# DRAM rows of adj^T and of the user side start at multiples of 256 bytes

## The chip, the cores and the metric

The kernel runs on all 8 cores of one Trainium2 chip, each with its share of the output rows and with no traffic between cores. The metric is the device time in microseconds of the slowest core. One profiled execution per kernel shows what each engine and each DMA queue did.

## The reference

```python
# x: 10000 x 128, adj: 10000 x 10000, item_feat: 10000 x 128
h = item_feat @ W_item.T + b_item
b = x @ W_user.T + b_user
x = x + relu(adj @ h + b)
out = (x - mean(x)) / sqrt(var(x) + 1e-5)      # over the 128 features
```

All tensors are float32. The work is nearly all in `adj @ h`: 10000 x 10000 x 128.

## The kernel before

Each core takes 1250 of the 10000 rows (users), so it reads 50 MB of adj once, plus all items. The host stores the core's part of adj transposed and cut into chunks in the order of use. A chunk holds one or two blocks of 128 items (the very first has 16), one item per partition, and for each item the user columns. In DRAM a chunk is one contiguous piece, partition after partition. So a source row, what one partition gets in one load, has 10000 bytes (two blocks of 1250 words), 5000 bytes (one block), or, in the tail, 3984, 3968 or 2048 bytes (two blocks of 498, 496 or 256 users). Rows touch each other.

Work goes by groups of four blocks (21 groups). For each group TensorE first computes h of the group (`h_of`, line 323), VectorE adds the bias (line 454), and ScalarE and VectorE split h into two parts in a rounded format (lines 401 and 462), h_hi and h_lo. The adj chunk is split in the same manner, in units of one block: ScalarE rounds it to adj_hi (line 412), VectorE subtracts to get adj_lo (line 470). TensorE then adds three products for each unit, h_lo adj_hi, h_hi adj_hi and h_hi adj_lo, over three ranges of users (498, 496, 256) to three accumulators (line 344): 9 matmuls a unit. The last four groups, the tail, are loaded once for each range of users, so that the end of one range (residual, centring, squares, normalising, lines 478, 365, 418, 491) lies beside the matmuls of the next.

All loads and stores are issued by SyncE (SP) on one queue. `load_chunk` (line 266) writes into a ring `raw` of 20000 words in each partition; it waits until VectorE has read what stood there (`lo_ready`), and at most 8 loads are open. `load_items` (line 254) brings items in rows of 4096 bytes for two groups at once; these rows lie at multiples of 4096 bytes from the tensor's start except in the first pieces. The user side, x^T with W_user^T and b_user, comes in one load of 128 rows of 5516 bytes (line 279).

Of the kernel before, what the change touches and what calls it, by code (L numbers as in the profile page):

```python
# [28 lines left out]
P = 128  # L29
N = 10000  # L30
D = 128
EPS = 1e-5
ROWS = N // CORES
# [30 lines left out]
Unit = namedtuple("Unit", "chunk group b0 blocks first_row rows parts words")  # L64


def lay_out():

    plan = [(g, 0, ROWS) for g in range(BODY)]
    plan += [(g, first, rows) for first, rows in RANGES for g in range(BODY, len(GROUPS))]  # L70
    chunks, units, at = [], [], 0
    for g, first, rows in plan:
        _, blocks, parts = GROUPS[g]
        step = 1 if g < ONE_BEFORE or ONE_FROM <= g < BODY else CHUNK_BLOCKS
        for c0 in range(0, blocks, step):
            n = min(step, blocks - c0)
            unit_blocks = BODY_UNIT if g < BODY else TAIL_UNIT
            for b in range(c0, c0 + n, unit_blocks):
                m = min(unit_blocks, c0 + n - b)
                units.append(Unit(len(chunks), g, b, m, first, rows, parts, m * rows))  # L80
            chunks.append(Chunk(g, c0, n, first, rows, parts, n * rows, at))
            at += parts * n * rows
    return chunks, units


def ring(sizes, capacity):
# [8 lines left out]
    return places, overwritten  # L95


CHUNKS, UNITS = lay_out()
GROUP_UNITS = [[u for u, unit in enumerate(UNITS) if unit.group == g] for g in range(len(GROUPS))]
TAIL_UNITS = [u for u, unit in enumerate(UNITS) if unit.group >= BODY]  # L100
LAST_UNIT = [max(u for u in TAIL_UNITS if UNITS[u].first_row == first) for first, _ in RANGES]
# [7 lines left out]
LOADS = 8  # L109
# [30 lines left out]
def group_words(g):  # L140

    _, blocks, parts = GROUPS[g]
    return blocks * parts
# [21 lines left out]
def build(nc, adj_t, item_t, item_consts, user_consts, out):  # L165
    ctx = ExitStack()
    with ctx:
        def sb(name, shape, dtype=FP32):
            return ctx.enter_context(nc.sbuf_tensor(name, shape, dtype))
# [4 lines left out]
        def sem(name):  # L174
            return ctx.enter_context(nc.semaphore(name))
# [12 lines left out]
        user_side = sb("user_side", [P, ROWS + D + 1])  # L188
# [21 lines left out]
        user_side_loaded = sem("user_side_loaded")  # L210
        item_loaded = [sem(f"item_loaded{i}") for i in range(ITEM_SLOTS)]
        raw_loaded = [sem(f"raw_loaded{i}") for i in range(LOADS)]
# [31 lines left out]
        @block.sync  # L244
        def _(sp):
            def load_items(i):

                if i >= ITEM_SLOTS:
                    first, n = ITEM_PIECES[i - ITEM_SLOTS]
                    sp.wait_ge(h_product, first + n)  # L250
                first, n = ITEM_PIECES[i]
                words = sum(group_words(g) for g in range(first, first + n))
                at = P * sum(group_words(g) for g in range(first))
                sp.dma_start(items[:, i % ITEM_SLOTS, 0:words],
                             item_t[at:at + P * words].rearrange("(p w) -> p w", p=P)
                             ).then_inc(item_loaded[i % ITEM_SLOTS], 16)

            def load_chunk(c):
                chunk = CHUNKS[c]


                before = max(RAW_BEFORE[c], c - LOADS)
                if before >= 0:
                    sp.wait_ge(lo_ready, LAST_UNIT_OF_CHUNK[before] + 1)
                src = adj_t[chunk.at:chunk.at + chunk.parts * chunk.words]
                sp.dma_start(raw[0:chunk.parts, RAW_AT[c]:RAW_AT[c] + chunk.words],  # L266
                             src.rearrange("(p w) -> p w", p=chunk.parts)).then_inc(raw_loaded[c % LOADS], 16)

            sp.dma_start(item_side[:, :], item_consts).then_inc(item_side_loaded, 16)
            load_items(0)  # L270
            loaded = 1
            for c in range(len(CHUNKS)):

                while loaded < len(ITEM_PIECES) and ITEM_PIECES[loaded][0] <= CHUNKS[c].group + H_AHEAD and c > ITEMS_AFTER:
                    load_items(loaded)
                    loaded += 1
                load_chunk(c)
                if c == X_LOAD_AFTER:
                    sp.dma_start(user_side[:, :], user_consts).then_inc(user_side_loaded, 16)  # L279

            stores = 0
            for s, (first, rows) in enumerate(RANGES):

                sp.wait_ge(o_ready, s + 1)
                whole = rows // P
                sp.dma_start(out[first:first + whole * P, :].rearrange("(q p) d -> p q d", p=P),
                             o[:, s, 0:whole, :]).then_inc(out_stored, 16)
                stores += 1
                if rows % P:
                    sp.dma_start(out[first + whole * P:first + rows, :], o[0:rows % P, s, whole, :]  # L290
                                 ).then_inc(out_stored, 16)
                    stores += 1

            sp.wait_ge(out_stored, 16 * stores)
# [13 lines left out]
        def _(pe):  # L308
            started = [False] * len(RANGES)

            def h_of(g):

                _, blocks, parts = GROUPS[g]
                i = PIECE_OF_GROUP[g]
                first = sum(group_words(f) for f in range(ITEM_PIECES[i][0], g))

                pe.wait_ge(item_loaded[i % ITEM_SLOTS], 16 * (i // ITEM_SLOTS + 1))

                if g >= 2:
                    pe.wait_ge(h_sum_ready, g - 1)  # L320
                for b in range(blocks):
                    at = first + b * parts
                    last = nc.tensor.matmul(ps_h[g % 2][0:parts, b, :], items[:, i % ITEM_SLOTS, at:at + parts],  # L323
                                            w_item_t, start=True, stop=True)
                last.then_inc(h_product, 1)
# [66 lines left out]
        def _(act):  # L392
            def h_split(g):

                _, blocks, parts = GROUPS[g]

                act.wait_ge(h_sum_ready, g + 1)

                if g >= H_SLOTS:
                    act.wait_ge(unit_used, GROUP_UNITS[g - H_SLOTS][-1] + 1)  # L400
                nc.scalar.copy(h_hi[0:parts, g % H_SLOTS, 0:blocks, :], h_sum[0:parts, g % H_SUM_SLOTS, 0:blocks, :]  # L401
                               ).then_inc(h_hi_ready, 1)
# [42 lines left out]
        def _(dve):  # L445
            def h_add(g):

                _, blocks, parts = GROUPS[g]
                dve.wait_ge(h_product, g + 1)

                if g >= H_SUM_SLOTS:
                    dve.wait_ge(h_lo_ready, g - H_SUM_SLOTS + 1)
                bias = b_item_row[0:parts, :].rearrange("p (o d) -> p o d", o=1).to_broadcast([parts, blocks, D])
                nc.vector.tensor_tensor(h_sum[0:parts, g % H_SUM_SLOTS, 0:blocks, :], ps_h[g % 2][0:parts, 0:blocks, :],  # L454
                                        bias, ALU.add).then_inc(h_sum_ready, 1)
# [70 lines left out]

def lay_out_adj(adj_rows):

    flat = np.empty(N * ROWS, adj_rows.dtype)
    for c in CHUNKS:  # L530
        first = (GROUPS[c.group][0] + c.b0) * P
        part = adj_rows[c.first_row:c.first_row + c.rows, first:first + c.blocks * c.parts]
        part = part.reshape(c.rows, c.blocks, c.parts).transpose(2, 1, 0)
        flat[c.at:c.at + c.parts * c.words] = part.ravel()
    return flat


# [30 lines left out]
```

## Time and profile before

| | |
|---|---|
| time, median of 3 runs | 186.7 us (186.36 to 187.09) |
| span of the profiled execution, slowest core (core 2) | 186.1 us (time around the span, from the median: 0.6 us) |
| spans of the 8 cores | 184.3 to 186.1 us |
| TensorE busy (matmuls) | 170.5 us, 92% |
| VectorE busy | 141.9 us, 76% |
| ScalarE busy | 112.5 us, 60% |
| DMA: moved, mean rate | 56.75 MB, 305 GB/s |
| DMA's share of the chain that ended last | 59% |

The time of the profiled execution is its span, from the first to the last instruction; what lies around it isn't in the trace, and the 0.6 us are the difference to the median of the runs. Matmuls are pipelined, so a busy TensorE isn't at its peak. The DMA share is the mean busy share of the core's 16 DMA engines.

### The profile page before, as it was taken

The page shows a single profiled execution, that of the slowest core. Times are in us where ns is not written, and L with a number is a line of the kernel's source. Part 1 is how long each engine was busy: PE and PEld are TensorE (multiplying, and loading weights), DVE is VectorE, ACT ScalarE, POOL GpSimd, SP SyncE. Part 2 cuts the span into 40 slices and gives each one's busy share as a digit, 9 for nine tenths or more (in the row PEclk, how much of TensorE's full clock was granted, in tenths as well). Part 3 has the DMA queues.
Part 4 walks back from the last instruction along what each step waited for, and adds up shares of the span by engine and source line. Part 5 has one row for each costly group of instructions (what it writes and reads, how often), then busy time and mean ns, then how long its engine had stood idle before and what let it go on. Part 6 is the DMA issues. An engine that isn't in the chain of part 4 may idle for free.

```text
span 186.1 us, 2431 instructions; the slowest of 8 cores (184.3 to 186.1 us)
## 1 busy us (share of the span) xinstructions
PE 170.5 (92%) x903; PEld 142.9 (77%) x903; DVE 141.9 (76%) x145; ACT 112.5 (60%) x135; POOL 1.1 (1%) x8
## 2 busy tenths in 40 slices
PE   7508999999999999999999989999999999999961
PEld 2408878888888888888878868888888776777951
DVE  0262776897978978898599868898988877979941
ACT  3131696666646754776566567767676757689441
POOL 2000000000000000000000000000000000000000
PEclk9855889999999999999999999999999999999995
DMA  5999999999999999999999999999999999998702
GB/s 96 279 314 335 342 329 317 345 331 340 328 341 315 338 361 325 324 333 341 329 340 334 334 333 336 322 329 335 331 332 321 339 326 327 340 326 254 190 5 83
DMA packets 12163, 56.75 MB, mean 305 GB/s; under 512 B 1286, under 2 KB 2664, under 8 KB 9080
## 3 DMA queue, kind: packets, MB, share of 16 engines
q1 hardware_dynamic: 12152, 56.60, 92.3%
q8 instruction: 7, 0.11, 0.3%
q14 instruction: 4, 0.03, 0.0%
HBM read 55.96 MB, written 0.64 MB: 304 GB/s over the span
## 4 chain that ended last, share of the span: by engine, by line
DMA 59%; PE 21%; DVE 11%; ACT 6%; SPq 1%; issue 1%; ACTq 0%
DMA raw<-adj_t 53%; PE acc L344 15%; DVE adj_lo L470 9%; DMA items<-item_t 6%; PE ps_h L323 5%; ACT adj_hi L412 3%; ACT squares L418 1%; PE acc L356 1%; DVE o L491 1%; SPq L266 1%; ACT std L423 1%; PE ps_y L365 0%; DVE h_sum L454 0%; DVE rstd L486 0%; SPq L279 0%
## 5 line engine op out<-in xcount | busy, mean ns | idle before, releaser
L470 DVE TENSOR_TENSOR adj_lo<-raw,adj_hi 128x1250 fp32r<-128x1250 f32 (+4 forms) x87 | 113.8, 1337 | 17.3 <-ACT adj_hi L412 16.9
L412 ACT CAST adj_hi<-raw 128x1250 fp32r<-128x1250 f32 (+4 forms) x87 | 96.2, 1140 | 46.7 <-DMA raw<-adj_t 46.5
L344 PE MATMUL acc<-adj_hi,h_lo 128*128 128x496 f32 (+3 forms) x237 | 61.7, 363 | 1.3 <-ACT adj_hi L412 1.1
L344 PE MATMUL acc<-adj_lo,h_hi 128*128 128x496 f32 (+3 forms) x237 | 61.3, 362 | 0.1
L344 PE MATMUL acc<-adj_hi,h_hi 128*128 128x496 f32 (+3 forms) x237 | 59.7, 355 | 0.0
L344 PEld LDWEIGHTS acc<-adj_lo,h_hi 128*128 128x128 f32 (+1 forms) x237 | 39.6, 191 | 9.4 <-DVE adj_lo L470 4.0
L344 PEld LDWEIGHTS acc<-adj_hi,h_lo 128*128 128x128 f32 (+1 forms) x237 | 39.9, 192 | 8.0 <-issue 2.7
L344 PEld LDWEIGHTS acc<-adj_hi,h_hi 128*128 128x128 f32 (+1 forms) x237 | 40.2, 191 | 6.0
L323 PE MATMUL ps_h<-item_side,items 128*128 128x128 f32 (+1 forms) x158 | 23.4, 297 | 7.2 <-DMA items<-item_t 7.2
L323 PEld LDWEIGHTS ps_h<-item_side,items 128*128 128x128 f32 (+1 forms) x158 | 21.4, 208 | 9.4 <-DMA items<-item_t 5.5
L454 DVE TENSOR_TENSOR h_sum<-ps_h,item_side 128x512 f32<-128x512 f32 (+2 forms) x21 | 13.8, 655 | 17.3 <-PE ps_h L323 17.3
L401 ACT CAST h_hi<-h_sum 128x512 fp32r<-128x512 f32 (+2 forms) x21 | 12.4, 592 | 20.8 <-DVE h_sum L454 20.8
L462 DVE TENSOR_TENSOR h_lo<-h_sum,h_hi 128x512 fp32r<-128x512 f32 (+2 forms) x21 | 13.8, 655 | 2.9 <-ACT h_hi L401 2.9
L372 PE MATMUL ps_y<-warm 128*128 128x512 bf16 x8 | 3.5, 625 | 1.2 <-DVE warm L494 1.2
L365 PE MATMUL ps_y<-centre,y 128*128 128x128 f32 (+2 forms) x20 | 2.9, 281 | 1.9 <-DVE y L478 1.9
L365 PEld LDWEIGHTS ps_y<-centre,y 128*128 128x128 f32 (+2 forms) x20 | 2.4, 188 | 2.5 <-issue 2.5
L418 ACT ACTIVATE squares<-ps_y 128x128 f32<-128x128 f32 (+2 forms) x10 | 2.6, 274 | 2.3 <-PE ps_y L365 2.3
L372 PEld LDWEIGHTS ps_y<-warm 128*128 128x128 bf16 x8 | 1.0, 142 | 2.8 <-issue 1.6
L486 DVE RECIPROCAL rstd<-std 128x3 f32<-128x3 f32 (+3 forms) x5 | 0.6, 158 | 3.1 <-ACT std L423 3.1
L356 PE MATMUL acc<-user_side,w_user_res 128*128 128x498 f32 (+2 forms) x6 | 2.3, 512 | 0.0
L478 DVE SCALAR_TENSOR_TENSOR y<-acc,user_side 128x498 f32<-128x498 f32 (+2 forms) x3 | 1.9, 647 | 0.3 <-PE acc L344 0.3
L418 ACT ACTIVATION_READ_ACCUMULATOR squares<-ps_y 128x1 f32 (+2 forms) x10 | 2.0, 202 | 0.0
(16 smaller groups left out, 7.8 us busy)
## 6 DMA issues: line engine op xcount, KB each, us to landing
raw<-adj_t SPq DMA_DIRECT2D x24, 1250.0 KB, 24.5
raw<-adj_t SPq DMA_DIRECT2D x14, 625.0 KB, 14.0
items<-item_t SPq DMA_DIRECT2D x8, 512.0 KB, 21.1
raw<-adj_t SPq DMA_DIRECT2D x8, 498.0 KB, 11.7
raw<-adj_t SPq DMA_DIRECT2D x8, 496.0 KB, 9.6
raw<-adj_t SPq DMA_DIRECT2D x8, 256.0 KB, 6.0
user_side<-user_consts SPq DMA_DIRECT2D x1, 689.5 KB, 8.9
items<-item_t SPq DMA_DIRECT2D x2, 256.0 KB, 12.3
```

The source lines that it names most:

```text
L323: last = nc.tensor.matmul(ps_h[g % 2][0:parts, b, :], items[:, i % ITEM_SLOTS, at:at + parts], w_item_t, start=True, stop=True)
L344: last = nc.tensor.matmul(acc[s][:, 0:rows], weights[0:unit.parts, h_slot, unit.b0 + b, :], moving[0:unit.parts, at:at + rows], start=not ...
L356: nc.tensor.matmul(acc[s][:, 0:rows], w_user_res[:, :], x_t[:, first:first + rows], start=False, stop=False)
L365: last = nc.tensor.matmul(ps_y[s][0:n, q // P, :], y[:, at:at + n], centre[:, :], start=True, stop=True)
L372: nc.tensor.matmul(ps_y[0][:, :, :], warm[:, 0:P], warm[:, :], start=True, stop=True)
L401: nc.scalar.copy(h_hi[0:parts, g % H_SLOTS, 0:blocks, :], h_sum[0:parts, g % H_SUM_SLOTS, 0:blocks, :]).then_inc(h_hi_ready, 1)
L412: nc.scalar.copy(split_of(adj_hi, u), raw_of(unit)).then_inc(hi_ready, 1)
L418: last = nc.scalar.activation(squares[0:n, q // P, :], ps_y[s][0:n, q // P, :], ACT.Square, accum_out=sum_sq[0:n, s, q // P:q // P + 1])
L454: nc.vector.tensor_tensor(h_sum[0:parts, g % H_SUM_SLOTS, 0:blocks, :], ps_h[g % 2][0:parts, 0:blocks, :], bias, ALU.add).then_inc(h_sum_r ...
L462: nc.vector.tensor_tensor(h_lo[0:parts, g % H_SLOTS, 0:blocks, :], h_sum[0:parts, g % H_SUM_SLOTS, 0:blocks, :], h_hi[0:parts, g % H_SLOTS ...
L470: nc.vector.tensor_tensor(split_of(adj_lo, u), raw_of(UNITS[u]), split_of(adj_hi, u).bitcast(FP32), ALU.subtract).then_inc(lo_ready, 1)
L478: nc.vector.scalar_tensor_tensor(out=y[:, first:first + rows], in0=acc[s][:, 0:rows], scalar=b_user_col, in1=x_t[:, first:first + rows], o ...
```

## The change

The host puts every source row of a chunk at a multiple of 64 words (256 bytes) from the start of the tensor and fills the gap behind it with zeros. The kernel's loads take the same words of each row as before, and step over the gap. The same is done for the user side: 1379 words a row become a pitch of 1408. Pitches of adj^T become 1280 words for 1250, 2560 for 2500, 1024 for 996 and for 992, and 512 stays 512. The order of instructions on each engine, their shapes at the on-chip end, their waits and the places in `raw` are as before. Items, the item side and the output aren't touched.

```diff
+LINE = 64
+def pitch_of(words):
+    return -(-words // LINE) * LINE
...
             chunks.append(Chunk(g, c0, n, first, rows, parts, n * rows, at))
-            at += parts * n * rows
-    return chunks, units
+            at += parts * pitch_of(n * rows)
+    return chunks, units, at
...
-                src = adj_t[chunk.at:chunk.at + chunk.parts * chunk.words]
+                src = adj_t[chunk.at:chunk.at + chunk.parts * pitch_of(chunk.words)]
                 sp.dma_start(raw[0:chunk.parts, RAW_AT[c]:RAW_AT[c] + chunk.words],
-                             src.rearrange("(p w) -> p w", p=chunk.parts)).then_inc(raw_loaded[c % LOADS], 16)
+                             src.rearrange("(p w) -> p w", p=chunk.parts)[:, 0:chunk.words]).then_inc(raw_loaded[c % LOADS], 16)
...
-                    sp.dma_start(user_side[:, :], user_consts).then_inc(user_side_loaded, 16)
+                    sp.dma_start(user_side[:, :], user_consts[:, 0:ROWS + D + 1]).then_inc(user_side_loaded, 16)
...
-    flat = np.empty(N * ROWS, adj_rows.dtype)
+    flat = np.zeros(ADJ_WORDS, adj_rows.dtype)
...
-        flat[c.at:c.at + c.parts * c.words] = part.ravel()
+        pitch = pitch_of(c.words)
+        flat[c.at:c.at + c.parts * pitch].reshape(c.parts, pitch)[:, 0:c.words] = part.reshape(c.parts, c.words)
...
-        user_consts = np.concatenate([x[rows].T, w_user.T, b_user[:, None]], axis=1)
+        user_consts = np.concatenate([x[rows].T, w_user.T, b_user[:, None],
+                                      np.zeros((P, pitch_of(ROWS + D + 1) - ROWS - D - 1), x.dtype)], axis=1)
```

## Rows read from the trace of the kernel before

**Rows 1.** Span and mean granted TensorE clock of the cores.
```profile
core 2: 186.1 us, clock 0.953
...
core 7: 184.3 us, clock 0.962
```

**Rows 2.** The page: forty slices of the span, DMA share in tenths and rate.
```profile
DMA  5999999999999999999999999999999999998702
GB/s 96 279 314 335 342 329 317 345 331 340 328 341 315 338 361 325 324 333 341 329 340 334 334 333 336 322 329 335 331 332 321 339 326 327 340 326 254 190 5 83
```

**Rows 3.** The page: DMA queue and bytes read.
```profile
q1 hardware_dynamic: 12152, 56.60, 92.3%
...
HBM read 55.96 MB, written 0.64 MB: 304 GB/s over the span
```

**Rows 4.** Chain that ended last: start us, us, what.
```profile
3.54 11.03 DMA items<-item_t
...
44.12 0.89 PE ps_h L323 x8
45.01 6.87 PE acc L344 x36
...
57.64 27.46 DMA raw<-adj_t
...
177.72 0.62 ACT adj_hi L412
```

**Rows 5.** Three stretches, cores 0 and 7: PEclk, DMA share, GB/s last.
```profile
20.00:118.00 98.00, 97.41 (x526) 81.63 (x526) 81.23 (x73) 63.01 (x60) 0.00 (x0) 1.00 0.99 333
122.00:139.00 17.00, 16.99 (x95) 14.61 (x94) 14.62 (x14) 11.34 (x11) 0.00 (x0) 1.00 0.99 331
143.00:161.00 18.00, 17.97 (x76) 12.74 (x75) 14.54 (x13) 11.92 (x13) 0.00 (x0) 1.00 0.98 329
...
20.00:118.00 98.00, 98.00 (x537) 85.83 (x536) 81.85 (x75) 62.88 (x60) 0.00 (x0) 0.96 0.99 335
122.00:139.00 17.00, 17.00 (x96) 14.78 (x95) 14.71 (x14) 11.54 (x11) 0.00 (x0) 1.00 0.98 328
143.00:161.00 18.00, 17.13 (x76) 13.33 (x75) 14.33 (x14) 12.06 (x13) 0.00 (x0) 1.00 0.99 332
```

**Rows 6.** Two short stretches, of core 7 and of core 1.
```profile
87.90:89.90 2.00, 2.00 (x12) 1.75 (x12) 2.00 (x2) 0.00 (x0) 0.00 (x0) 1.00 1.00 375
...
159.80:160.90 1.10, 0.33 (x2) 0.30 (x2) 0.40 (x1) 0.87 (x2) 0.00 (x0) 1.00 1.04 397
```

**Rows 7.** Issue of the adj loads on SP: ns min/median/max.
```profile
L266 SPq DMA_DIRECT2D raw<-adj_t x63: 327/328/680, 1.7 to 171.5; - x63
```

**Rows 8.** The page: loads of adj, KB each, us to landing.
```profile
raw<-adj_t SPq DMA_DIRECT2D x24, 1250.0 KB, 24.5
raw<-adj_t SPq DMA_DIRECT2D x14, 625.0 KB, 14.0
...
raw<-adj_t SPq DMA_DIRECT2D x8, 498.0 KB, 11.7
raw<-adj_t SPq DMA_DIRECT2D x8, 496.0 KB, 9.6
raw<-adj_t SPq DMA_DIRECT2D x8, 256.0 KB, 6.0
```

**Rows 9.** Core 2: a window without item rows, then three with them.
```profile
22.00:30.00 8.00, 8.00 (x35) 6.33 (x34) 5.26 (x7) 5.48 (x6) 0.00 (x0) 0.81 1.00 331
30.50:34.50 4.00, 4.00 (x24) 3.48 (x23) 4.00 (x4) 3.73 (x4) 0.00 (x0) 1.00 0.98 319
...
64.00:69.50 5.50, 5.50 (x34) 4.91 (x33) 4.53 (x5) 3.40 (x3) 0.00 (x0) 1.00 0.97 347
...
114.50:120.50 6.00, 6.00 (x36) 5.24 (x35) 5.07 (x6) 3.91 (x4) 0.00 (x0) 1.00 0.99 323
```

**Rows 10.** Core 2, the stretch of the 2048-byte rows.
```profile
163.00:170.00 7.00, 6.75 (x30) 5.06 (x29) 5.98 (x9) 6.35 (x16) 0.00 (x0) 1.00 0.94 308
```

More of the change, by code:

```diff
@@ L95, in ring @@
     return places, overwritten
-CHUNKS, UNITS = lay_out()
+CHUNKS, UNITS, ADJ_WORDS = lay_out()
 GROUP_UNITS = [[u for u, unit in enumerate(UNITS) if unit.group == g] for g in range(len(GROUPS))]
```

## The prediction, made before the changed kernel ran

> **What bounds the kernel now.** I first read the spans and granted clocks. The eight cores end between 184.3 and 186.1 us, and core 2 is the slowest [rows 1]. The profiled execution has a span of 186.1 us; the runs have a median of 186.7 us, so 0.6 us lie around the span, and I carry them over. Then I read the page's forty slices: from slice 2 to slice 36 the DMA digit is 9 without a break, at some 330 GB/s [rows 2]. The input queue moved 56.60 MB, and 55.96 MB were read from DRAM [rows 3]. That is exactly what the code asks for (50.0 MB adj, 5.1 MB items, the rest constants), so the counter counts requested bytes and can't show bytes fetched and thrown away.
>
> The chain of waits says which of two busy resources sets the end. Until 52.8 us it lies on TensorE: eight h matmuls (0.89 us) and 36 accumulating ones (6.87 us) per group, end to end. From 57.64 us on it is mostly transfers of adj^T, the first one 27.46 us long [rows 4]. Such a long piece is a chunk queued behind six or seven others, so its length follows the queue's rate. The last chunk lands at 177.72 us, and 8.4 us of arithmetic, statistics and stores follow, which the change doesn't touch.
>
> The rate itself: in 20 to 118 us each of the eight cores takes 333 to 335 GB/s with its 16 engines busy 0.99 of the time; that stretch has rows of 10000 bytes and item rows of 4096. In 122 to 139 us (rows of 5000 bytes) the mean of the eight is 330.6, in 143 to 161 us (3984 and 3968 bytes) 332.4 GB/s [rows 5], where the first and the last of the eight cores stand. The engines are busy, but they aren't at their own limit: for 1.1 us core 1 took 397 GB/s out of 3984- and 3968-byte rows, and for 2 us core 7 took 375 out of 10000-byte rows [rows 6]. What limits them is what the memory gives when all cores ask. In a sentence that nothing else needs: the Trainium skill, HBM Reference, section Specifications, gives a core about 358 GB/s of its pair's memory, and 334 is 93% of that.
>
> **The change, part by part.** No instruction moves, on any engine; the same 63 loads of adj^T, with the same shapes at the on-chip end, are issued in the same order with the same waits. What changes:
>
> 1. *Issue.* A load whose source rows touch each other becomes one whose rows have a pitch. The sequencer takes 327 to 328 ns for each of most of the 63 [rows 7]; the pattern keeps its two dimensions and its 128 rows, so 0. If it cost 0.1 us more each, that would lie beside a queue over 10 us deep [rows 8] and cost the end nothing.
>
> 2. *Where rows start.* Now, by the code, a 10000-byte row starts at one of 16 offsets from a multiple of 256, on average 120 bytes above it; 5000-byte rows 124; 3984-byte rows 120; 3968-byte rows 64; 2048-byte rows all 128. Times their numbers (24, 14, 8, 8 and 8 loads of 128 rows [rows 8]) that is 0.369 + 0.222 + 0.123 + 0.066 + 0.131 = 0.91 MB, and some 0.02 MB for the user side. Afterwards it is 0. If memory and engines pay for these bytes in full, the saving is 0.93 MB at 334 GB/s = 2.8 us. If they don't pay, it is 0. These are the two ends of the gain.
>
>    Which end is nearer? If the lead-in bytes were paid in full, 5000-byte rows (2.4% of them) would run 1.3% below the first stretch (1.1%, since a tenth of its bytes are item rows, aligned already): 329.7. They run at 330.6, 1.0% below. The 3984- and 3968-byte rows (about 2.4%) should be 1.3% below too, and are 0.5% below. Shorter rows have other reasons to be a little slower, as there are more of them, so this leaves anything between nothing and some two thirds. A second look is in the item windows of core 2: the six in which item rows land (about 30% of the bytes, all aligned) have a time-weighted mean of 333.2 GB/s, the six between them 331.5 [rows 9], where four of the twelve stand. Full payment wants 0.4% more, and 0.5% is there, but single windows scatter from 319 to 347, so it tells little. Against payment stand the 397 and 375 GB/s [rows 6]: misaligned rows don't cap an engine anywhere near 334. And each row is read in long runs, where a partly used first line costs the memory a part of one line out of 40. I take a tenth of the full price, 0.3 us.
>
>    The cover holds for the whole range: a group has 2 x 1.28 MB of adj and 0.26 MB of items, 2.82 MB, or 8.45 us at 334 GB/s, where TensorE needs 0.89 + 6.87 = 7.76 us [rows 4]. TensorE can follow a supply that is 8% faster, so a gain of 2.8 us (1.7%) would reach the end.
>
> 3. *The rows' pitch.* 10000 becomes 10240, 5000 becomes 5120, 3984 and 3968 become 4096 bytes; 2048 stays. adj^T grows from 50.0 to 51.2 MB in DRAM, but the gaps aren't read: cost 0 in bytes. The new pitches are round numbers, and 16 engines that walk rows at a round pitch can meet on the same part of memory. From below this costs nothing, as for the item rows (contiguous, 4096-byte pitch), which lose nothing [rows 9]. From above I take the only adj rows that have a round pitch now, the 2048-byte ones: 308 GB/s at a share of 0.94 is 328 for a full share, against 334/0.99 = 337, so 2.7% less [rows 10]. On the 48 MB with a new pitch (144 us at 334) that is 3.9 us. I take 0, since the item rows are as long as most rows here, the 2048-byte rows are short and in the tail.
>
> 4. *The start.* TensorE's first real work waits until 14.6 us for items behind 2 MB of adj^T and user rows [rows 4]. The saving there is at most 1.7% of 11 us, 0.2 us, and is contained in the 2.8.
>
> Sum: 186.1 - 0.3 + 0 + 0.6 = 186.4 us.
>
> **A rule that speaks for the edit.** The Trainium skill, DMA: Bandwidth & Descriptors, section How a descriptor splits into AXI transactions, says that a read which doesn't start at a multiple of 256 bytes begins at the boundary below and pays for the unused bytes. The peaks [rows 6] show that it does not set the rate here, and the three stretches [rows 5] neither confirm nor refute it; by the rule alone the time would be 183.9.
>
> **The rivals.**
> - *Lead-in bytes are paid* (faster). Mechanism: each row's first read fetches from the 256-byte boundary below, and the memory, the bound, delivers those bytes. For: the stretch of 5000-byte rows is 1.0% below the first, in the right order. Against: the 3984-byte stretch is 0.5% below, and short peaks are unharmed. In full it gives 186.7 - 2.8 = 183.9; it counts as faster from a third of that.
> - *Round pitch* (slower). Mechanism: at 10240- and 4096-byte pitch the engines, which start their rows together, ask the same part of memory, and wait for each other. For: the 2.7% [rows 10]. Against: item rows. It gives 186.7 + 3.9 = 190.6. It decides once the rate on those 144 us falls by 0.65% (0.93 us), to below 332 GB/s in 20 to 118 us.
> - *The change doesn't do what it says*: only row starts relative to the tensor's start are aligned. If the tensor itself starts off such a multiple, rows merely share one offset. No row shows addresses. The time would be 186.7 or a little less, which falls in the likeliest case.
>
> **How the numbers follow.** Likeliest, little or no effect: 0.52, 186.4 us, its own range 185.7 to 187.2. Lead-in bytes paid to a third or more: 0.30, 183.9 to 185.7. Round pitch hurts: 0.18, 187.7 to 190.6. The range that leaves out two in ten: down to 184.0 (nearly all of the first rival) and up to 188.6 (half of the second). Half a per cent, 0.93 us, is about what a measurement of this kernel can tell from no change. Faster 0.30, same 0.52, slower 0.18.
>
> **What would show it.** In the profile after: the rate in 20 to 118 us at 333 to 336 GB/s and the last chunk landing at 177 to 178 us (likeliest); 338 to 340 GB/s and a landing at 175 (bytes paid; if so, most in the stretch of 5000-byte rows, where it should rise by 2.4%); below 332 (round pitch). If the rate rises but the span doesn't fall, the cover by TensorE was misjudged. DRAM bytes read should stay at 55.96 MB, and packets at their number. I would be wrong if the first stretch's rate moves by more than 0.6%.

## The result, and the profile after

Twenty runs of each: 186.15 us after (185.08 to 187.16), 186.69 us before (185.9 to 187.62). The ratio is 0.9968, 95% interval 0.9952 to 0.9983: 0.3% less, by 0.54 us, small but not zero. A second comparison (below) gave 0.9956 (0.9941 to 0.9972). Both intervals exclude 1; I take 0.996, or 0.7 us. Two of the experiments' executions fell into a slower state (201.94 us of the body-only kernel, 198.12 us of the one with the power-of-two pitch), and the medians and ratios below leave them out.

One number ahead of the prediction has to be corrected first. In every run with its spans listed, the time lies 1.8 us above the longest span, not 0.6 us. So the profiled execution of before, with its span of 186.1 us [rows 1], was one of about 187.9 us, above all twenty timed ones. The span of 184.5 us below is one of 186.3 us, an ordinary one. Of the 1.6 us between the two profiles some 1.1 us are therefore not the change's. For this reason the kernel before was profiled again, as the first experiment.

Spans of the cores after, as in [rows 1]:

```profile
core 3: 184.5 us, clock 0.957
...
core 6: 182.0 us, clock 0.980
```

The page after, as in [rows 2] and [rows 3]: forty slices with DMA share and rate, the input queue, and the bytes read.

```profile
DMA  5999999999999999999999999999999999999502
GB/s 114 275 310 329 356 332 335 350 340 334 357 338 337 333 340 353 331 345 343 325 309 295 341 360 324 336 330 328 343 320 357 329 338 326 316 336 289 158 7 84
DMA packets 12163, 56.75 MB, mean 308 GB/s; under 512 B 1286, under 2 KB 2664, under 8 KB 9080
...
q1 hardware_dynamic: 12152, 56.60, 93.2%
...
HBM read 55.96 MB, written 0.64 MB: 307 GB/s over the span
```

The same bytes in the same 12152 packets, as forecast: the gaps aren't read. The chain that ended last, as in [rows 4] (start us, us, what):

```profile
45.44 6.87 PE acc L352 x36
...
76.45 6.85 PE acc L352 x36
...
89.06 28.29 DMA raw<-adj_t
...
169.95 6.19 DMA raw<-adj_t
176.16 0.62 ACT adj_hi L420
```

TensorE stays on the chain until 83 us, where before it handed over at 52.8 us. If the data come earlier in the first half, it takes longer until TensorE has used up what was loaded ahead. How much of the 30 us this is isn't shown: the kernel before, profiled again, handed over at 67.2 us. Then transfers set the end again, and the last chunk lands at 176.16 us. Behind it stand 8.3 us, as before.

The three stretches of cores 0 and 7 after, as in [rows 5] (the last three columns are TensorE's granted clock, the DMA share and GB/s):

```profile
20.00:118.00 98.00, 97.87 (x541) 85.24 (x540) 82.80 (x75) 65.19 (x63) 0.00 (x0) 0.98 1.00 338
122.00:139.00 17.00, 17.00 (x100) 15.11 (x99) 14.77 (x13) 10.86 (x10) 0.00 (x0) 1.00 1.00 326
143.00:161.00 18.00, 17.98 (x84) 13.99 (x83) 15.40 (x15) 12.39 (x13) 0.00 (x0) 1.00 1.00 326
...
20.00:118.00 98.00, 97.72 (x539) 83.94 (x539) 83.41 (x76) 64.91 (x63) 0.00 (x0) 1.00 1.00 338
122.00:139.00 17.00, 17.00 (x101) 15.17 (x100) 15.47 (x14) 11.83 (x11) 0.00 (x0) 1.00 1.01 335
143.00:161.00 18.00, 18.00 (x86) 14.51 (x85) 15.44 (x14) 12.21 (x13) 0.00 (x0) 1.00 0.99 324
```

In the stretch of 10000-byte rows the mean of the eight cores is 337.5 GB/s against 334.0 in the first profile. In the next two it is 327.3 and 328.5, against 330.6 and 332.4. So these two windows, where the lead-in bytes are the largest share, show no gain. Single windows of 17 us scatter from 320 to 335 between cores, and in the profile after the stream is 1 to 2 us further along at the same clock time, so that a window holds other bytes than before. I read no loss into them either; a count by bytes stands behind the experiments.

### The profile page after: what moved, and what is told of

Read it like the earlier page. It is cut to its first block, busy times and chain, and to the rows that moved or that the text cites. A ratio compares the mean times of both kernels' runs of the same rounds, so it can differ in the third digit from the quotient of the medians.

```text
span 184.5 us, 2431 instructions; the slowest of 8 cores (182.0 to 184.5 us)
## 1 busy us (share of the span) xinstructions
PE 169.1 (92%) x903; PEld 142.4 (77%) x903; DVE 141.7 (77%) x145; ACT 112.4 (61%) x135; POOL 1.1 (1%) x8
## 3 DMA queue, kind: packets, MB, share of 16 engines
q1 hardware_dynamic: 12152, 56.60, 93.2%
## 4 chain that ended last, share of the span: by engine, by line
DMA 44%; PE 38%; DVE 10%; ACT 5%; SPq 1%; issue 1%; ACTq 0%
DMA raw<-adj_t 38%; PE acc L352 30%; DVE adj_lo L478 8%; PE ps_h L331 6%; DMA items<-item_t 6%; ACT adj_hi L420 3%; ACT squares L426 1%; PE acc L364 1%; DVE o L499 1%; SPq L274 1%; ACT std L431 1%; PE ps_y L373 0%; DVE h_sum L462 0%; DVE rstd L494 0%; SPq L287 0%
## 5 line engine op out<-in xcount | busy, mean ns | idle before, releaser
L331 PE MATMUL ps_h<-item_side,items 128*128 128x128 f32 (+1 forms) x158 | 22.9, 293 | 8.0 <-DMA items<-item_t 8.0
L331 PEld LDWEIGHTS ps_h<-item_side,items 128*128 128x128 f32 (+1 forms) x158 | 20.9, 205 | 10.3 <-DMA items<-item_t 6.6
```

## The experiments

Each kernel was timed in five rounds beside the kernel before. All ratios below are to that one, with their 95% intervals. "The rate" is the mean over the eight cores of the stretch 20 to 118 us, of which one core's row is shown.

**The kernel before, again.** No edit.

> The kernel before, unchanged, timed against itself, and a second profile of it. If the profiled execution of before was an ordinary one, the rates come out again as 333.7 (20 to 118 us), 330.3 (122 to 139) and 331.5 GB/s (143 to 161), mean of eight cores, and the slowest span is near 186.1 us. If it was a long one, as a time around the span of 1.8 us in every run of the changed kernel suggests, the slowest span is near 184.9 us and some of the difference between the two first profiles isn't the change's. The ratio should be 1.000 within 0.003.

Measured: 186.95 us, ratio 0.9991 (0.9967 to 1.0015), slowest span 185.3 us, rate 336.3. Core 0, then the chain of the slowest core where TensorE hands over:

```profile
20.00:118.00 98.00, 96.87 (x533) 82.62 (x532) 82.17 (x75) 63.21 (x60) 0.00 (x0) 1.00 0.99 336
...
60.33 6.86 PE acc L344 x36
...
70.21 29.06 DMA raw<-adj_t
```

So a second profile of the same kernel moves the rate by 0.7%, as much as the change seems to. No single pair of profiles can carry the verdict here. Groups of them are used below.

**All rows 252 bytes above a multiple of 256**, pitch as changed:

```diff
+SHIFT = 63
...
-    chunks, units, at = [], [], 0
+    chunks, units, at = [], [], SHIFT
```

> The changed kernel with the whole of adj^T shifted by 63 words: same pitches, every row starts 252 bytes above a multiple of 256. Theory A (lead-in bytes are paid in full by the memory): 252 bytes on each of some 7950 rows are 2.0 MB, at 334 GB/s 6.0 us more than the changed kernel, so about 192 us, and the rate in 20 to 118 us falls by 2.3% to 329 GB/s. Theory B (lead-in bytes are free, the small gain comes from elsewhere, the pitch or chance): 186.2 us as the changed kernel, rate 337. Theory C (they are paid to a third): 188 us.

Measured: 188.21 us, ratio 1.0062 (1.004 to 1.0085), rate 334.4. Against the changed kernel at 0.996 that is 1.0%, 1.9 us, where full payment wants 6.0. A start 252 bytes off the grid has a price, of about a third of its bytes (the size of theory C).

```profile
20.00:118.00 98.00, 97.19 (x528) 83.32 (x527) 81.18 (x73) 63.60 (x61) 0.00 (x0) 0.98 0.99 334
```

**Only the body aligned, only the tail aligned.** The first gives rows of 1250 words and more their pitch, the second only the shorter ones (whose first chunk is also moved up to a multiple of 256).

```diff
-    return -(-words // LINE) * LINE
+    return -(-words // LINE) * LINE if words >= 1250 else words
```

> Only rows of 10000, 5000 and the user side start at multiples of 256; the tail's rows of 3984 and 3968 bytes touch each other as before. Theory A' (the tail's round pitch of 4096 bytes costs what the body gains): faster than the changed kernel by about 0.5 to 1 us, so 185.3 us. Theory B' (start alignment helps everywhere alike or nowhere): 186.2 to 186.4 us, as the changed kernel or a little slower.

> Only rows of 3984, 3968 and 2048 bytes start at multiples of 256, the body is as before. Theory A' (the 4096-byte pitch costs): 187 us or more, slower than before by 0.3 to 0.8 us. Theory B': 186.5 us, no slower than before. If the tail alone gives the whole 0.5 us, the gain in the body is lost before the end.

Measured: body only 186.86 us, ratio 0.9983 (0.9956 to 1.001), rate 337.4; tail only 187.47 us, ratio 1.0006 (0.9979 to 1.0033), rate 335.0. Core 0 of the two in turn:

```profile
20.00:118.00 98.00, 97.54 (x535) 83.22 (x536) 82.90 (x75) 63.80 (x61) 0.00 (x0) 1.00 1.00 338
```
```profile
20.00:118.00 98.00, 97.78 (x535) 82.92 (x534) 82.26 (x75) 63.55 (x61) 0.00 (x0) 1.00 0.99 336
```

The body-only kernel isn't faster than the change, so the tail's pitch of 4096 bytes takes nothing back (A' falls). The tail alone gives nothing that can be seen in the time. The two intervals overlap, so the times don't say where the gain sits. That the body has a part in it rests on the rates: with the body's rows packed 334.0, 336.3 and 335.0 (mean 335.1), with them aligned 337.5, 336.9 and 337.4 (mean 337.3, the middle one from the repeat below). The groups don't overlap and differ by 0.65%, which over the 98 us is 0.6 us, the size of the measured gain.

**All rows 128 and all rows 240 bytes above**, as with 252, with `SHIFT` 32 and 60.

> The changed kernel with adj^T shifted by 32 words: every row starts 128 bytes above a multiple of 256, about the average of before, pitches as changed. A 10000-byte row still touches 40 pieces of 256 bytes, as aligned (a 5000-byte row 21 against 20, a 3984-byte row 17 against 16). Theory A (each byte ahead of the start is paid alike, to about a third, as the 252-byte run showed): half of that run's loss, 1.0047 times the changed kernel, so as before the change (ratio to before 1.001), rate in 20 to 118 us 335.5. Theory B (what costs is one more piece of 256 bytes touched by a row, not the bytes ahead): the 10000-byte rows run as aligned, 337 GB/s, and only the short rows lose, ratio to before 0.999.

> Every row starts 240 bytes above a multiple of 256, 12 bytes less than in the run with 252. A 10000-byte row then ends just at a multiple of 256 and touches 40 pieces, where with 252 it touches 41; the 5000-, 3984- and 3968-byte rows touch one more in both. Theory A (bytes ahead of the start): as with 252, ratio to before 1.006, rate in 20 to 118 us 334. Theory B (number of pieces): the 10000-byte rows run as aligned, 337 GB/s, and the ratio is near 1.001.

Measured: 128 bytes 187.01 us, ratio 0.9996 (0.9977 to 1.0016), rate 336.8; 240 bytes 187.07 us, ratio 0.9992 (0.9972 to 1.0013), rate 336.0. By the time both lose what the change gained, 0.3 to 0.4%, and no more. By the rate the 10000-byte rows do not lose all of it: 336.8 is nearly that of the aligned rows (336.9 to 337.5), and 336.0 lies within what packed rows had (334.0 to 336.3). Core 0 of the two in turn:

```profile
20.00:118.00 98.00, 97.25 (x534) 82.87 (x533) 82.50 (x75) 63.81 (x62) 0.00 (x0) 1.00 1.00 338
```
```profile
20.00:118.00 98.00, 97.28 (x538) 83.37 (x537) 82.28 (x76) 64.01 (x61) 0.00 (x0) 1.00 0.99 335
```

The loss isn't in proportion to the bytes ahead: 240 costs no more than 128 and clearly less than 252. Twelve bytes more turn 0.9992 into 1.0062. So a price for each byte ahead (theory A) does not fit. What 252 adds for the 10000-byte rows is one more piece of 256 bytes touched (41 for 40), or a start that is no multiple of 16. The next but two tells these apart.

**Pitch a power of two.** Rows are aligned, but 16384 bytes apart for 10000, 8192 for 5000 and the user side.

```diff
-    return -(-words // LINE) * LINE
+    return 1 << (words - 1).bit_length()
```

> All rows start at multiples of 256, with a pitch of 16384 bytes for the 10000-byte rows, 8192 for the 5000-byte ones and the user side, 4096 and 2048 for the rest. Rival of the round pitch: if it costs at 10240, it costs more at 16384, 190 us or more, rate below 332 in 20 to 118 us. If the pitch doesn't matter: 186 to 186.5 us and 337 GB/s as the changed kernel.

Measured: 195.85 us (193.97 to 196.57), ratio 1.0429 (1.0385 to 1.0472), rate 331.0. A pitch can cost time, as the slower rival says. Two rows of its slowest core, the start and the 10000-byte rows, then the kernel before at the start, then the slices of the page:

```profile
3.00:15.00 12.00, 3.84 (x19) 1.95 (x17) 4.06 (x7) 2.45 (x4) 0.00 (x0) 0.88 1.03 191
20.00:112.00 92.00, 87.81 (x459) 74.42 (x458) 69.45 (x65) 53.84 (x52) 0.00 (x0) 0.95 0.99 331
```
```profile
3.00:15.00 12.00, 4.79 (x21) 2.84 (x20) 4.15 (x7) 2.45 (x4) 0.00 (x0) 0.71 0.96 277
```
```profile
GB/s 126 172 221 321 333 318 317 343 322 331 331 324 348 317 356 296 357 328 354 304 350 310 349 335 349 253 319 262 272 266 333 350 236 308 298 343 317 206 39 40
```

The pitch of 8192 bytes hurts most: 191 GB/s with the DMA engines busy all the time (share 1.03) in 3 to 15 us, where 5000-byte and user rows load, against 277 in the first profile of before (mean of the eight cores 196 against 282). It dips again to 253 to 272 in four of the slices from the 26th to the 30th, where the 5000-byte rows come back. The 16384-byte pitch costs 2% of the rate, 331.0 against 337.

**The changed kernel again.** No edit.

> The changed kernel again, for a second profile and a second comparison on another chip run. If the small gain is real: ratio 0.995 to 0.999, rate in 20 to 118 us 337 against 334 to 336 of before. If it was chance: ratio 1.000 and a rate of 334 to 336.

Measured: 186.45 us, ratio 0.9956 (0.9941 to 0.9972), rate 336.9. The interval excludes 1 again: the gain is small and repeats.

```profile
20.00:118.00 98.00, 97.76 (x542) 84.10 (x541) 83.03 (x76) 64.86 (x62) 0.00 (x0) 1.00 1.00 337
```

**All rows 4 bytes above**, `SHIFT` 1, and **multiples of 64 bytes only**, `LINE` 16 for 64.

> Every row starts 4 bytes above a multiple of 256, pitches as changed. No row touches one more piece of 256 bytes than aligned, and the bytes ahead are 4. Theory B (one more piece costs): as the changed kernel, ratio to before 0.996, 337 GB/s in 20 to 118 us. Theory D (what made 252 slower than 240 is that 252 is no multiple of 16, a start off the grid costs): as the 252-byte run, ratio 1.004 or more and 334 GB/s.

> Rows start at multiples of 64 bytes only (pitch 10048, 5056, 4032 and 3968 bytes). Theory B: a 10000-byte row touches 40 pieces of 256 bytes at starts of 0, 64, 128 and 192 bytes above, as aligned, and the short rows touch one more in part: ratio to before 0.997. If a start at 256 itself is what counts: as the runs with 128 and 240, ratio 0.9995 and 336 GB/s.

Measured: 4 bytes 186.66 us, ratio 0.9948 (0.9927 to 0.9969), rate 337.4; multiples of 64 187.78 us, ratio 1.0013 (0.9991 to 1.0035), rate 335.3. Core 0 of the two in turn:

```profile
20.00:118.00 98.00, 97.33 (x535) 83.11 (x535) 82.19 (x75) 63.89 (x62) 0.00 (x0) 1.00 1.00 337
```
```profile
20.00:118.00 98.00, 97.04 (x535) 84.30 (x534) 81.98 (x76) 63.71 (x61) 0.00 (x0) 0.98 0.99 336
```

A start 4 bytes off the grid costs nothing, so the word "aligned" isn't the point, and D falls. B as I had put it, that only one more piece of 256 bytes touched costs, fails at the multiples of 64: there a 10000-byte row touches 40 pieces as when aligned, and yet the whole gain is gone and the rate is that of packed rows.

The layout offers another reading, which no run was made for. The aligned pitches 10240, 5120, 4096 and 2048 are multiples of 1024 bytes too, so the change puts every row of adj^T on that coarser grid, and none of the runs singles out 256. Count pieces of 512 bytes from the tensor's start, for one 10000-byte row (rate beside it) and for all rows of adj^T against the aligned layout (ratio beside it):

| layout | pieces, one 10000-byte row | rate, GB/s | pieces, all rows | ratio |
|---|---|---|---|---|
| aligned | 20 | 337.5, 336.9 | 100% | 0.9968, 0.9956 |
| 4 bytes above | 20 | 337.4 | 101.0% | 0.9948 |
| body only | 20 | 337.4 | 101.3% | 0.9983 |
| 128 bytes above | 20 | 336.8 | 103.9% | 0.9996 |
| multiples of 64 | 20.5 | 335.3 | 104.2% | 1.0013 |
| 240 bytes above | 20 | 336.0 | 104.9% | 0.9992 |
| packed (before) | 20.5 | 334.0, 336.3 | 105.2% | 1 |
| tail only | 20.5 | 335.0 | 106.0% | 1.0006 |
| 252 bytes above | 21 | 334.4 | 108.0% | 1.0062 |

The ratios rise with the count, within their intervals, though not in proportion to it, and the multiples of 64, which pieces of 256 bytes can't explain, fall into place. This is a fit found after the runs: pieces of 1024 bytes give nearly the same order, and no row shows where the tensor itself starts.

**The loads alone.** No matmul, split or normalising; a load waits for the earlier load in its place instead of for VectorE. Once with each layout. Of the edit, the wait of an adj load:

```diff
-                    sp.wait_ge(lo_ready, LAST_UNIT_OF_CHUNK[before] + 1)
+                    sp.wait_ge(raw_loaded[before % LOADS], 16 * (before // LOADS + 1))
```

> Only the loads, with the layout of before: no matmul, no split, no normalising, the outputs are stores of zeros; a load waits for the earlier load in its place instead of for VectorE. 56 MB at 336 GB/s are 167 us, so 172 to 176 us in all. If the engines on chip hold back the loads, it is faster than that (rate over 345).

> The same loads with the layout of the change. Bytes ahead paid in full: 2.8 us less than with the packed layout. Paid to a tenth to a third, as the shifted rows show: 0.3 to 0.9 us less. If the gain in the body is given back by TensorE and VectorE in the tail, the difference here is larger than the 0.6 to 0.8 us of the whole kernel; if it is given back in the transfers themselves, it is equal.

Measured: packed 180.66 us (180.21 to 181.58), ratio to the whole kernel before 0.9634 (0.9601 to 0.9666); aligned 180.16 us (179.66 to 180.78), ratio 0.9606 (0.9576 to 0.9635). Rates 337.0 and 339.0. Core 0 of the two:

```profile
20.00:118.00 98.00, 0.00 (x0) 0.00 (x0) 1.00 0.99 338
```
```profile
20.00:118.00 98.00, 0.00 (x0) 0.00 (x0) 1.00 1.00 339
```

I had expected 172 to 176 us, too little: at the start and in the tail of shorter rows the rate is below 337 here too. The page of the packed one shows it in its first three and last slices:

```profile
GB/s 135 257 310 339 335 331 342 333 340 326 333 354 320 344 322 362 326 326 345 332 331 324 355 329 344 337 335 321 336 340 326 337 351 327 338 338 316 297 110 143
```

With no arithmetic at all the kernel is only 3.7% shorter, so the loads set the time, at nearly the same rate with and without compute (337.0 against 334.0 to 336.3 packed, 339.0 against 336.9 to 337.5 aligned). The difference between the layouts is 0.5 us in time and 0.6% in rate, as in the whole kernel. With intervals this wide (each 0.3% to a side) the 0.5 us isn't shown by itself; it agrees. Nothing suggests that TensorE or VectorE gives part of the gain back.

**The same profiles, counted by bytes.** The transfer records of the profiles above give the time at which a core has received so many bytes, and so compare the same rows with each other, where a window of the clock does not. Below are means of the eight cores, one profile each, in us. The first 6 MB have 5000-byte rows and the user side in them, the next 28 MB are mostly 10000-byte rows, and the last column is the way from 45.7 to 55.5 MB, tail rows only.

| layout | first 6 MB | next 28 MB | 45.7 to 55.5 MB |
|---|---|---|---|
| packed (two profiles) | 22.7, 22.6 | 84.0, 83.4 | 30.9, 30.7 |
| tail only | 22.6 | 83.6 | 30.3 |
| multiples of 64 | 22.5 | 83.8 | 30.8 |
| aligned (two profiles) | 22.4, 22.3 | 83.3, 83.3 | 30.2, 30.5 |
| body only | 22.3 | 83.3 | 30.5 |
| 4 bytes above | 22.3 | 83.3 | 30.8 |
| 128 bytes above | 22.4 | 83.4 | 30.7 |
| 240 bytes above | 22.4 | 83.5 | 31.0 |
| 252 bytes above | 22.5 | 84.0 | 31.2 |
| loads alone, packed | 22.5 | 83.0 | 29.6 |
| loads alone, aligned | 22.4 | 82.6 | 29.7 |

The aligned rows lead at the start and in the body, so the gain isn't the 10000-byte rows' alone. In the tail they lead in the whole kernel, but not with the loads alone, so a gain there isn't shown. What 128 and 240 bytes lose against the aligned layout stands, in these profiles, mostly in the tail's short rows.

## Why the prediction was right, and where it missed

*What bounds it.* The loads as the bound, all eight cores at the same rate: right, and shown by the loads alone. That it is the memory, and not the transfer engines at such rows, rests on the two short peaks [rows 6] only; no run had fewer cores. That a faster supply reaches the end is borne out as far as 0.6 us can: TensorE followed.

*The base.* The 0.6 us around the span was wrong, it is 1.8 us, and I had taken the long execution of the profile for an ordinary one. The sum came out near only because 0.6 was chosen to lead from this span to the median.

*Issue.* 0, right: packets and bytes are the same, and an adj load takes SyncE 328 ns in the middle, as in [rows 7]:

```profile
L274 SPq DMA_DIRECT2D raw<-adj_t x63: 327/328/733, 1.6 to 169.9; - x63
```

*Bytes ahead of the row's start.* Forecast 0.3 us between 0 and 2.8; measured 0.54 us, and 0.4% or 0.8 us in the second comparison. The direction and the lower part of the bracket were right, but the term was under-sized by about half: I had put it at a tenth of the full price, and it is a fifth to three tenths. It fell on the near side of the half per cent both times. That the term came out near is in part luck, for its measure isn't borne out: by bytes ahead, 240 should cost nearly twice what 128 costs, and costs no more, and the multiples of 64 have fewer bytes ahead than packed rows (0.63 against 0.91 MB) and no gain. The Trainium skill, DMA: Bandwidth & Descriptors, section How a descriptor splits into AXI transactions, says that a start off a multiple of 256 bytes pays for the unused bytes. The 252-byte run (1.0% more than aligned) agrees with this in sign, but not in size (1.9 of 6.0 us), and 240 costing no more than 128 does not agree.

*The sign of being wrong.* I had written that I would be wrong if the first stretch's rate moved by more than 0.6%. It moved by 1.0% between the two first profiles (334.0 to 337.5), and by 0.65% between the groups. So the time fell where it was forecast, and this sign came up all the same. It was set finer than one profile repeats (0.7%), and by the groups it says what the term above says: more is paid than I took. The last chunk landed at 176.16 us, between the 177 to 178 us of the likeliest case and the 175 us of the first rival.

*The tensor's own start.* The third rival, that the tensor starts off a multiple of 256 and all rows share an offset, isn't excluded by an address. But with the starts moved by 0 and 4 bytes the kernel is fastest and with 128, 240 and 252 slower, which is what a tensor on the grid would give.

*Where it would show.* I said that if bytes were paid, the 5000-byte stretch would rise most, by 2.4%. In the window of 122 to 139 us it didn't rise (327.3 after, 330.6 before), and by bytes the first 6 MB, with 5000-byte rows in them, came 1.2% sooner. Neither is 2.4%. The rise in the first stretch is 0.65% between the groups of profiles. My weighing of the three stretches of before against each other rested on differences of 0.5 to 1.0%, and a second profile of the same kernel moved the first stretch by 0.7%. Those rows couldn't carry it; a repeat would have been needed.

*The pitch.* 0 at 10240, 5120 and 4096 bytes: no cost was seen, as of the layouts with these pitches only the one 252 bytes above is slower than packed rows. Pitch and start were changed together, so that a small cost under the gain isn't excluded. With pitches of 8192 and 16384 bytes the kernel was 4.3% slower. My upper bound from the 2048-byte rows (2.7% in rate) was for another thing: these are slow at the tail in every layout, 296 to 320 GB/s in 163 to 170 us as means of the eight cores.

*What stays open.* Which property of the aligned layout gives the 0.4%. Starts at 0 or 4 bytes above a multiple of 256 with the pitch 10240 are fast; at 128 or 240, with the same pitch, the whole kernel is no faster than packed; at 252 slower. With the pitch 10048 and starts at 0, 64, 128 and 192 the gain is gone. A cost for each piece of 512 bytes touched fits the order of all nine layouts, as the table shows, one for each piece of 1024 nearly, and a cost that grows with the bytes ahead but not evenly may fit too. None was isolated: starts at 256 or 512 bytes above, which would tell these grids apart, and packed starts with another pitch weren't run.

## What to carry to other kernels

When all cores read long contiguous rows and the loads set the time (334 to 337 GB/s a core), aligning the rows' starts was worth 0.3 to 0.4% here, a quarter of what counting the bytes ahead says; do it where it is free. The pitches that gained, 10240, 5120 and 4096 bytes, are multiples of 1024 as well as of 256, and which of these counts is open. When padding, don't go on to the next power of two without measuring: pitches of 8192 and 16384 bytes cost ten times the gain. Before reading 1% out of two profiles, profile one of the kernels twice, and check what lies around the span with the listed runs.

## What the runs showed of the hardware

Rows of 5000 and 5516 bytes at a pitch of 8192 loaded at 191 GB/s instead of 277 with the DMA engines busy all the time (share 1.03), and 10000-byte rows at 16384 lost 2% (331.0 against 337). The Trainium skill, DMA: Bandwidth & Descriptors, section Latency and other measured facts, lists a fall in rate at row pitches of large powers of two, from 512 KiB up. Here a fall is seen at 8 KiB, with rows shorter than the pitch; whether its cause is the same isn't shown.

A start 12 bytes further on (252 instead of 240 bytes above a multiple of 256) cost 0.7%, from 0.9992 to 1.0062, while one 4 bytes above cost nothing (0.9948 against 0.9968 and 0.9956 aligned).
